# A decoder layer on one core: transposing the retention queries with DVE blocks and SP transfers instead of TensorE

## The chip, the cores and the metric

The kernel runs on one core of one Trainium2 chip. The metric is the device time of one execution in microseconds (us); of several runs the median is taken. The engines are PE (TensorE), DVE (VectorE), ACT (ScalarE), POOL (GpSimd) and SP (SyncE, which here only issues transfers). Semaphores order them; each engine works through its own instruction list in order, so a wait holds up everything that is written behind it on that engine.

## The reference, cut to what matters

One decoder layer over 8 rows (B = 8) of 512 tokens by 512 features, in float32, each of three sublayers followed by a layer norm:

```python
qkv = x @ wqkv.T                                   # 8 heads of 64; q, k get a rotary factor
scores = einsum('bhid,bhjd->bhij', q, k) * decay   # causal, decaying with distance: retention
ret = einsum('bhij,bhjd->bhid', scores, v)         # then one mean and variance per head
x = layernorm(x + (mish(x @ wg.T) * norm(ret)) @ wo.T)
x = layernorm(x + softmax(x @ ctx.T / sqrt(512), masked) @ ctx)
x = layernorm(x + relu(x @ w_up + b_up + lora) @ w_down + b_down + lora)   # 4-bit weights, FF = 2048
```

The change lies in the first line's way to the second: the queries of each row have to be turned from token-major to feature-major before the scores.

## The kernel before

A float32 product is made of three matmuls on high and low parts (`split3`). Retention is done for all rows first (`retention_phase`), then the other two sublayers (`ffn_rows`). The change lies in the first phase alone.

**Parts.** Each engine runs `part(b, ret, proj, more)` for b = -1 (projections of row 0 only), b = 0 to 6 (retention of row b and, woven into it, the projections of row b + 1) and b = 7 (retention only). b = 1 to 5 are a hardware loop. "Part 1" below is b = 1. `more` is false from b = 6 on.

**Order in a part with both, on PE.** First four passes p = 0 to 3: scores of head pair p (`scores`; p = 0 was done at the end of the part before), the q and k projection of token chunk p of the next row (`project_qk`), head statistics ("ST"), `retention(b, p)`. Then a list written out by hand, `THEN_BOTH`: gate projections ("G", 0 to 3), value projections ("V"), the low-rank products of the stock ("L", see below), and the transposes ("T", t) with t even for queries and odd for keys, t // 2 the head pair. Then `project_out` for four chunks with the state products, and `scores(b + 1, 0)`.

**Transposes.** `transpose_qk(b, t)` makes four PE transposes of 128x128 out of `qk_tok` into one of two PSUM tiles `psc` (L905); ACT copies the tile into `q_T` or `k_T` (L1159), and PE waits for that copy (`t_read`) before it reuses the tile.

**Rotation.** DVE (`rotate`, L1262 to L1266) and POOL (L1493, L1498) turn the projection of a chunk into `qk_tok`, and POOL's last operation counts up `rot_done`.

**PSUM tiles of the list.** The items G, V, ST and L share two tiles `pas` in turn. Item n may start when ACT has read item n - 2 (`pas_read`); so L 2 waits until ACT has read G 3.

**The stock.** Beside retention the kernel dequantizes 28 weight tiles, four "turns" per part. ACT's turn, at the place of "L" in its list: copy the low-rank product (L569), split the next factors (L550), and make the high part of the tile before (`hi`, L587). `hi` waits until that tile's predecessor has been stored in HBM and landed. POOL splits (L557), makes the low part (`lo`, L591) and adds (L582). SP's turn issues, each with its own wait: the factor load (`load_lora`, L542), the code load (`load_q`, L532), two scale loads (`load_s`, L537), and the store of the tile before (`store`, L546).

**SP's order in a part.** The load of the next row but one into `x_raw` (1 MB, L793) first, then the store and load of `x_tok`, then the four turns. In part 6 the first load is that of the first row of the next phase (`load_x1`). ACT splits `x_raw` into `x_h` at the end of the list (L1210), DVE into `x_l` between the residuals.

In `ffn_rows` the same job as the change's is already done in another way: DVE transposes 32x32 blocks of four 128x512 chunks (`blocks`, L372) and SP places them by 16 transfers of 64 KB (`place`, L243).

Of the kernel before, what the change touches and what calls it, by code (L numbers as in the profile page):

```python
# [25 lines left out]
ACT = mybir.ActivationFunctionType  # L26
AX = mybir.AxisListType

B, S, D = 8, 512, 512
P = 128  # L30
NH, HD, ROT = 8, 64, 32
NC = S // P
NK = D // P
NP = NH // 2
# [8 lines left out]
Q = 32  # L43
# [6 lines left out]
             ("V", 2), ("L", 1), ("G", 3), ("V", 3), ("L", 2), ("L", 3)]  # L50
PASS_RET = [("ST", p) for p in range(NP)]

THEN_BOTH = [("G", 0), ("V", 0), ("ST", 3), ("T", 0), ("T", 1), ("G", 1), ("T", 2), ("V", 1), ("L", 0), ("T", 3),
             ("G", 2), ("T", 4), ("V", 2), ("L", 1), ("T", 5), ("G", 3), ("T", 6), ("V", 3), ("L", 2), ("T", 7)]
THEN_PROJ = [("G", 3), ("V", 0), ("T", 0), ("T", 1), ("V", 1), ("T", 2), ("T", 3), ("V", 2), ("T", 4), ("T", 5),
             ("V", 3), ("T", 6), ("T", 7)]
THEN_RET = [("ST", 3)]
# [607 lines left out]
def retention_phase(nc, sh, xT, x, ctxT, ctx_in, mask, wqkT, wvgT, woT, gnw, gnb, tab, consts, x1s, qs, ss, ls, wsc):  # L665
    with ExitStack() as stack:
# [6 lines left out]
        sem = sh.sem  # L673
# [37 lines left out]
        w_hi, w_lo = sem("w_hi"), sem("w_lo")  # L711
        xs_hi, xs_lo = sem("xs_hi"), sem("xs_lo")
        init = sem("init")
        qk_done, v_done, g_done, t_done, s_done = map(sem, ("qk_done", "v_done", "g_done", "t_done", "s_done"))
        sc_done, r_done, st_done = map(sem, ("sc_done", "r_done", "st_done"))
        o_done, o_read, pas_read, lnrs_done, x1_done = sh.o_done, sh.o_read, sh.pas_read, sh.lnrs_done, sh.x1_done
# [10 lines left out]
        def run(eng, part, start=0):  # L727

            part(-1, False, True, True)
            for b in range(start):  # L730
                part(b, True, True, True)
            with eng.Fori(start, B - 2) as b:
                part(b, True, True, True)
            part(B - 2, True, True, False)
            part(B - 1, True, False, False)

        def sync(sp):
            for k in range(NK):
                rows = slice(k * P, (k + 1) * P)
                sp.dma_start(qk_tok[:, k, :, :, :].rearrange("p a h d -> p (a h d)"), wqkT[rows, :]).then_inc(wx_in[k], 16)  # L740
                sp.dma_start(x_raw[:, k, :], xT[0, rows, :]).then_inc(wx_in[k], 16)
            sp.dma_start(tab_s[:, :, :], tab).then_inc(const_in, 16)
            sp.dma_start(cst[:, :], consts).then_inc(const_in, 16)
            for e in range(2):
                for n, g in enumerate((gnw, gnb)):
                    src = g[e:e + 1, :].to_broadcast([HD, NP])
                    sp.dma_start(gn_s[e * HD:(e + 1) * HD, n, :], src).then_inc(const_in, 16)
            wvg = wvgT.rearrange("(k p) n -> p k n", p=P)
            sp.dma_start(gate[:, :, :], wvg[:, :, D:2 * D]).then_inc(wg_in, 16)
            sp.dma_start(sc_T[:, :, :, :].rearrange("p a c q -> p a (c q)"),  # L750
                         woT.rearrange("(k p) n -> p k n", p=P)).then_inc(wo_in, 16)
            sp.dma_start(v_tok[:, :, :], wvg[:, :, 0:D]).then_inc(wv_in, 16)

            for n in range(NP - 1):
                stock.load_s(sp, n, n)
            stock.load_lora(sp, 0)
            stock.load_q(sp, 0)

            def part(b, ret, proj, more):
                def turn(i):  # L760
                    n = stock.at(b, i)
                    left = (NP if more else 0) + NP - 1 - i
                    if left >= 2:
                        stock.load_lora(sp, n + 2)
                        stock.load_q(sp, n + 2)
                    if left >= 3:
                        stock.load_s(sp, n + 3, (i + 3) % NP)
                    if not (isinstance(n, int) and n == 0):
                        stock.store(sp, n - 1)

                def context_ahead():
                    sp.wait_ge(t_done, 2 * NP * B)
                    sp.wait_ge(s_done, (NC - 1) * B)
                    memory.load_context(sp, 0, ctxT, ctx_in, mask)

                def weights_ahead():
                    sp.wait_ge(g_done, NP * B)
                    sp.wait_ge(v_done, NC * B)
                    sp.wait_ge(stock.stored, 16 * NF)
                    for k in range(NK):  # L780
                        for a, w in enumerate((w1_h, w1_l)):
                            sp.dma_start(w[:, k, :].rearrange("p (f c) -> p f c", f=4).bitcast(F32),
                                         wsc[4 * k:4 * k + 4, a].rearrange("f p c -> p f c")).then_inc(up_in, 16)

                if more:

                    if ret:
                        sp.wait_ge(xs_hi, NK * (b + 1))
                        sp.wait_ge(xs_lo, NK * (b + 1))
                    else:  # L790
                        sp.wait_ge(first_hi, NK)
                        sp.wait_ge(first_xlo, NK)
                    sp.dma_start(x_raw[:, :, :], xT[b + 2].rearrange("(k p) t -> p k t", p=P)).then_inc(x_in, 16)  # L793
                if proj and not more:
                    sp.wait_ge(xs_hi, NK * (b + 1))
                    sp.wait_ge(xs_lo, NK * (b + 1))
                    memory.load_x1(sp, 0, x1s)
                if not proj:
                    stock.store(sp, NB - 1)
                if ret and not (isinstance(b, int) and b == 0):  # L800
                    sp.wait_ge(x1_done, b)
                    sp.dma_start(x1s[b - 1].rearrange("(c p) n -> p c n", p=P), x_tok[:, :, :]).then_inc(x1_out, 16)
                    sp.wait_ge(x1_out, 16 * b)
                if ret:
                    sp.dma_start(x_tok[:, :, :], x[b].rearrange("(c p) n -> p c n", p=P)).then_inc(xtok_in, 16)
                if not ret:
                    stock.load_lora(sp, 1)
                    stock.load_q(sp, 1)
                elif proj:
                    for i in range(NP):  # L810
                        if not more and i == NP - 1:
                            context_ahead()
                        turn(i)
                    if not more:
                        weights_ahead()
            part(-1, False, True, True)
            part(0, True, True, True)
            with sp.Fori(1, B - 2) as b:
                part(b, True, True, True)
            part(B - 2, True, True, False)  # L820
            part(B - 1, True, False, False)

        def tensor(pe):
# [68 lines left out]

            def transpose_qk(b, t):

                if t == 0:
                    pe.wait_ge(rot_done, NC * (b + 1))
                    pe.wait_ge(qk_read, NC * (b + 1))
                    if isinstance(b, int) and b == 0:
                        pe.wait_ge(const_in, 16 * 6)
                if t >= 2:  # L900
                    pe.wait_ge(t_read, 2 * NP * b + t - 1)
                p = t // 2
                for c in range(NC):
                    src = qk_tok[:, c, t % 2, 2 * p:2 * p + 2, :].rearrange("p h d -> p (h d)")
                    last = nc.tensor.transpose(psc[t % 2][:, c, :], src, ident)  # L905
                last.then_inc(t_done, 1)

            def chunk_state(b, c, v3):
# [13 lines left out]
            def scores(b, p):  # L922

                if p == 0:
                    pe.wait_ge(t_read, 2 * NP * (b + 1))
                else:
                    pe.wait_ge(sc_read, NH * b + 2 * p)
                for c in range(NC):
# [152 lines left out]
        def scalar(act):  # L1081
# [69 lines left out]
            def part(b, ret, proj, more):  # L1151
                order = pass_order(ret, proj)

                def stage(what, i):
                    r = b + 1
                    if what == "T":
                        dst = (q_T, k_T)[i % 2]
                        act.wait_ge(t_done, 2 * NP * r + i + 1)
                        nc.scalar.activation(dst[:, i // 2, :], psc[i % 2][:, :, :], ACT.Copy).then_inc(t_read, 1)  # L1159
                        return  # L1160
                    bank = pas[order.index((what, i)) % 2]
                    if what == "ST":
# [59 lines left out]
        def vector(dve):  # L1222
# [32 lines left out]
            def rotate(b, c, qk=acc[:, :, :]):  # L1255
# [8 lines left out]
                nc.vector.tensor_tensor(rot_b[:, :, :, 1:ROT:2], ps[:, :, :, 0:ROT:2], sn[:, :, :, 1:ROT:2], ALU.mult)  # L1264
                dc = dec[:, c, :].rearrange("p (a h) -> p a h", a=2).unsqueeze(3).to_broadcast([P, 2, NH, HD - ROT])
                nc.vector.tensor_tensor(qk_tok[:, c, :, :, ROT:HD], ps[:, :, :, ROT:HD], dc, ALU.mult).then_inc(qk_read, 1)  # L1266

            def pair_moments(b, p, link):
                dve.wait_ge(r_done, NP * b + p + 1)
# [142 lines left out]
            def part(b, ret, proj, more):  # L1412
# [14 lines left out]
                for p in range(NP):  # L1427
                    if ret and p:
                        mask_scores(b, 2 * p)
                        mask_scores(b, 2 * p + 1)  # L1430
                        pair_variance(b, p - 1, link, st(p - 1))
                    if proj and ret:
                        rotate(b + 1, p)
                    if ret:
# [3 lines left out]
                        if p:  # L1438
                            gated(b, p - 1, link)
                if ret:  # L1440
                    pair_variance(b, NP - 1, link, st(NP - 1))
                    pair_affine(b, NP - 1, link)
                    finish_gate(b + 1, 0, link)
# [569 lines left out]
```

## Time and profile before

| | |
|---|---|
| median of 3 runs | 1400.85 us (1399.35 to 1404.27) |
| the profiled execution, its own time | 1399.87 us |
| its span, first to last instruction | 1398.1 us |
| mean granted TensorE clock | 0.993 |
| PE / DVE / ACT / POOL busy | 1365.4 / 849.2 / 476.9 / 291.5 us |

The span is that of one profiled execution; 1.8 us of its own time lie around it. Busy times are unions of an engine's instructions, and matmuls are pipelined: two starts lie closer together than one lasts. A row of the timeline gives the start, the time of the group, the engine, the line, the operation with its output and input, the count, and in brackets the idle time of the engine ahead of it with what ended it. Part 1 runs from about 140 to 216 us, part 2 from about 216 to 292 us.

### The profile page before, as it was taken

The page shows a single profiled execution, that of the slowest core. Times are in us where ns is not written, and L with a number is a line of the kernel's source. Part 1 is how long each engine was busy: PE and PEld are TensorE (multiplying, and loading weights), DVE is VectorE, ACT ScalarE, POOL GpSimd, SP SyncE. Part 2 cuts the span into 40 slices and gives each one's busy share as a digit, 9 for nine tenths or more (in the row PEclk, how much of TensorE's full clock was granted, in tenths as well). Part 3 has the DMA queues.
Part 4 walks back from the last instruction along what each step waited for, and adds up shares of the span by engine and source line. Part 5 has one row for each costly group of instructions (what it writes and reads, how often), then busy time and mean ns, then how long its engine had stood idle before and what let it go on. Part 6 is the DMA issues. An engine that isn't in the chain of part 4 may idle for free.

```text
span 1398.1 us, 19875 instructions
## 1 busy us (share of the span) xinstructions
PE 1365.4 (98%) x6976; PEld 1120.4 (80%) x6976; DVE 849.2 (61%) x1560; ACT 476.9 (34%) x825; POOL 291.5 (21%) x276
## 2 busy tenths in 40 slices
PE   8899999999999999979899999999999999999998
PEld 6788888888888888857688888888888888888886
DVE  4779787878788787985354445454543544545413
ACT  4416161524334252534323322233233222332221
POOL 3233443343435244433310000000000000000000
PEclk9999999999999999989999999999999999999999
DMA  8013324141413334287503113023031130230100
GB/s 261 8 67 94 126 81 153 59 145 66 133 65 126 107 108 127 80 310 245 161 6 97 31 31 92 9 41 91 10 91 30 30 94 7 45 87 13 48 0 30
DMA packets 177379, 119.03 MB, mean 85 GB/s; under 512 B 128320, under 2 KB 128448, under 8 KB 177344
## 3 DMA queue, kind: packets, MB, share of 16 engines
q1 hardware_dynamic: 177344, 118.57, 28.7%
q8 instruction: 21, 0.34, 0.1%
q14 instruction: 14, 0.11, 0.0%
HBM read 72.40 MB, written 31.46 MB: 74 GB/s over the span
## 4 chain that ended last, share of the span: by engine, by line
PE 89%; DVE 3%; ACT 2%; DMA 2%; issue 1%; POOL 1%; SPq 1%; POOLq 0%; DVEq 0%; ACTq 0%
PE pup L1677 8%; PE pup L1679 8%; PE pup L1678 8%; PE pdn L1677 8%; PE pdn L1679 8%; PE pdn L1678 8%; PE acc L825 4%; PE pas L825 4%; PE acc L826 4%; PE acc L827 4%; PE pas L827 3%; PE pas L826 3%; PE psc L932 2%; PE pret L954 2%; PE pret L825 2%; PE pret L827 2%
## 5 line engine op out<-in xcount | busy, mean ns | idle before, releaser
L1829 DVE TENSOR_TENSOR hid_l<-hid,hid_h 128x512 fp32r<-128x512 f32 x120 | 84.0, 700 | 324.1 <-ACT hid_h L1778 323.9
L1777 ACT ACTIVATE hid<-pup,bup_s 128x512 f32<-128x512 f32 x128 | 88.2, 689 | 491.6 <-PE pup L1679 491.6
L1677 PE MATMUL pup<-x_h,w_h 128*128 128x512 f32 x512 | 203.9, 398 | 0.0
L1679 PE MATMUL pup<-x_l,w_h 128*128 128x512 f32 x512 | 202.1, 395 | 0.0
L1678 PE MATMUL pup<-x_h,w_l 128*128 128x512 f32 x512 | 200.1, 391 | 0.0
L1679 PE MATMUL pdn<-wd,hid_h 128*128 128x512 f32 x480 | 188.4, 392 | 0.0
L1677 PE MATMUL pdn<-wd,hid_h 128*128 128x512 f32 x480 | 188.3, 392 | 0.0
L1678 PE MATMUL pdn<-wd,hid_l 128*128 128x512 f32 x480 | 188.1, 392 | 0.0
L1679 PEld LDWEIGHTS pup<-x_l,w_h 128*128 128x128 f32 x512 | 96.5, 188 | 22.6
L1678 PEld LDWEIGHTS pup<-x_h,w_l 128*128 128x128 f32 x512 | 96.9, 189 | 21.3
L1677 PEld LDWEIGHTS pup<-x_h,w_h 128*128 128x128 f32 x512 | 96.6, 189 | 20.2 <-issue 0.4
L1313 DVE RECIPROCAL sc_T<-sc_T 128x512 f32<-128x512 f32 x32 | 107.1, 3346 | 9.4 <-ACT sc_T L1182 9.3
L1678 PEld LDWEIGHTS pdn<-wd,hid_l 128*128 128x128 f32 x480 | 90.1, 188 | 20.6
L1679 PEld LDWEIGHTS pdn<-wd,hid_h 128*128 128x128 f32 x480 | 90.1, 188 | 20.4
L1677 PEld LDWEIGHTS pdn<-wd,hid_h 128*128 128x128 f32 x480 | 90.2, 188 | 20.1
L825 PE MATMUL acc<-w_h,x_h 128*128 128x512 f32 x224 | 90.7, 405 | 1.2 <-DVE state L1327 1.2
L826 PE MATMUL acc<-w_h,x_l 128*128 128x512 f32 x224 | 87.7, 392 | 0.0
L827 PE MATMUL acc<-w_l,x_h 128*128 128x512 f32 x224 | 87.3, 390 | 0.0
L1956 POOL TENSOR_TENSOR m_rs<-m_ve,half 128x4 f32<-128x4 f32 x7 | 7.1, 1011 | 384.7 <-DVE m_ve L454 384.7
L1778 ACT ACTIVATE hid_h<-pup,bup_s 128x512 fp32r<-128x512 f32 x120 | 81.9, 682 | 0.0
L557 POOL TENSOR_TENSOR pc_l_st<-pc_l_raw,pc_l_st 16x128 fp32r<-16x128 f32 (+1 forms) x56 | 49.7, 888 | 99.5 <-ACT pc_l_st L550 96.4
L1101 ACT ACTIVATE y_t<-pret,ab_b,ab 128x512 f32<-128x512 f32 x32 | 24.8, 775 | 93.8 <-DVE ab_b L1286 93.8
(237 smaller groups left out, 2624.2 us busy)
## 6 DMA issues: line engine op xcount, KB each, us to landing
w_scratch<-pc_hl SPq DMA_DIRECT2D x28, 512.0 KB, 3.6
x_l<-x_blocks SPq DMA_DIRECT2D x224, 64.0 KB, 2.1
x_tok<-in_x SPq DMA_DIRECT2D x8, 1024.0 KB, 5.2
x_scratch<-x_tok SPq DMA_DIRECT2D x8, 1024.0 KB, 10.8
x_raw<-x_scratch SPq DMA_DIRECT2D x8, 1024.0 KB, 5.6
out<-z_out SPq DMA_DIRECT2D x30, 256.0 KB, 2.0
pc_w<-in_ss SPq DMA_DIRECT2D x56, 128.0 KB, 2.9
pc_q<-in_qs SPq DMA_DIRECT2D x28, 256.0 KB, 2.8
```

The lines of the kernel that those rows point to most:

```text
L557: self.nc.gpsimd.tensor_tensor(self.l_st[rows, cols], self.l_raw[rows, cols], self.l_st[rows, cols].bitcast(F32), ALU.subtract).then_inc(s ...
L825: nc.tensor.matmul(dst, lh, rh, start=first, stop=False)
L826: nc.tensor.matmul(dst, ll, rh, start=False, stop=False)
L827: return nc.tensor.matmul(dst, lh, rl, start=False, stop=last)
L932: mm = nc.tensor.matmul(psc[e][:, c, :], k_T[rows, p, ts], q_T[rows, p, ts], start=True, stop=True)
L1313: link(nc.vector.reciprocal(tmp, tmp))
L1677: nc.tensor.matmul(dst, lh, rh, start=first, stop=False)
L1678: nc.tensor.matmul(dst, ll, rh, start=False, stop=False)
L1679: return nc.tensor.matmul(dst, lh, rl, start=False, stop=last)
L1777: nc.scalar.activation(hid[:, f % 2, :], pup[f % 2][:, :], ACT.Relu, bias=bup_s[:, f:f + 1])
L1778: nc.scalar.activation(hid_slot(f, held == 2)[0], pup[f % 2][:, :], ACT.Relu, bias=bup_s[:, f:f + 1]).then_inc(hid_done, 1)
L1829: return nc.vector.tensor_tensor(dst, a, hi.bitcast(F32), ALU.subtract)
```

## The change

For rows 1 to 7 the queries are no longer transposed by PE. `block_q`, new on DVE, transposes the 32x32 blocks of one chunk of queries into `x_raw`, which is free once the row's own input has been split; it runs after the masks of passes 1 to 3 for chunks 0 to 2, and after the last pass for chunk 3. SP's new `place_q` copies the blocks to `q_T` by 16 transfers of 64 KB: 12 of them ahead of turn 0, four inside turn 0 behind its factor load. The load into `x_raw` (`load_rows`) moves behind turn 0 and waits for all 16 transfers. T 0, 2, 4 and 6 leave `THEN_BOTH`, and the ACT copies with them; the keys alternate between the `psc` tiles. Row 0 stays as it was.

```diff
-THEN_BOTH = [("G", 0), ("V", 0), ("ST", 3), ("T", 0), ("T", 1), ("G", 1), ("T", 2), ("V", 1), ("L", 0), ("T", 3),
-             ("G", 2), ("T", 4), ("V", 2), ("L", 1), ("T", 5), ("G", 3), ("T", 6), ("V", 3), ("L", 2), ("T", 7)]
+THEN_BOTH = [("G", 0), ("V", 0), ("ST", 3), ("T", 1), ("G", 1), ("V", 1), ("L", 0), ("T", 3), ("G", 2), ("V", 2),
+             ("L", 1), ("T", 5), ("G", 3), ("V", 3), ("L", 2), ("T", 7)]
...
                     if left >= 2:
                         stock.load_lora(sp, n + 2)
+                        if i == 0:
+                            place_q(range(P // Q - 1, P // Q))
                         stock.load_q(sp, n + 2)
...
+                def load_rows():
+                    if not ret:
                         sp.wait_ge(first_hi, NK)
                         sp.wait_ge(first_xlo, NK)
+                    else:
+                        sp.wait_ge(qt_in, 16 * 16 * (b + 1))
+                    if more:
+                        sp.dma_start(x_raw[:, :, :], xT[b + 2].rearrange("(k p) t -> p k t", p=P)).then_inc(x_in, 16)
+                    else:
+                        memory.load_x1(sp, 0, x1s)
...
+                def place_q(groups):
+                    sp.wait_ge(qb_done, NC * (b + 1))
+                    sp.wait_ge(r_done, NP * (b + 1))
+                    for g in groups:
+                        for j in range(P // Q):
+                            dst = q_T[j * Q:(j + 1) * Q, :, :].rearrange("p k (c g t) -> p (k c) g t", c=NC, g=P // Q)
+                            blk = x_raw[g * Q:(g + 1) * Q, j, :].rearrange("p (n t) -> p n t", t=Q)
+                            sp.dma_start(dst[:, :, g, :], blk).then_inc(qt_in, 16)
...
                 elif proj:
-                    for i in range(NP):
+                    place_q(range(P // Q - 1))
+                    turn(0)
+                    load_rows()
+                    for i in range(1, NP):
...
+            def block_q(b, c):
+                dve.wait_ge(rot_done, NC * b + c + 1)
...
+                src = qk_tok[:, c, 0, :, :].rearrange("p h d -> p (h d)").rearrange("p (k j t) -> p k j t", k=NK, j=P // Q)
+                dst = x_raw[:, :, :].rearrange("p j (k c t) -> p k j c t", k=NK, c=NC)
+                nc.vector.transpose(dst[:, :, :, c, :], src).then_inc(qb_done, 1)
...
                         mask_scores(b, 2 * p + 1)
+                        block_q(b + 1, p - 1)
                         pair_variance(b, p - 1, link, st(p - 1))
...
                 if ret:
+                    block_q(b + 1, NC - 1)
                     pair_variance(b, NP - 1, link, st(NP - 1))
```

`scores(b, 0)` on PE gains a wait for the 16 transfers (`qt_in`).

## Rows read from the trace of the kernel before

**Rows 1.** The page: busy times, and the chain's shares by engine.
```profile
PE 1365.4 (98%) x6976; PEld 1120.4 (80%) x6976; DVE 849.2 (61%) x1560; ACT 476.9 (34%) x825; POOL 291.5 (21%) x276
...
PE 89%; DVE 3%; ACT 2%; DMA 2%; issue 1%; POOL 1%; SPq 1%; POOLq 0%; DVEq 0%; ACTq 0%
```
**Rows 2.** Busy time by engine in the list and output stretch of part 1.
```profile
174.80:216.30 41.50, 41.34 (x219) 34.19 (x220) 36.35 (x46) 25.39 (x47) 16.50 (x15) 1.00 0.28 91
```
**Rows 3.** Timeline of PE: transposes and what follows, L 2 (L563), next part.
```profile
180.02 1.07 PE L905 MATMUL psc<-cst,qk_tok 128*128 128x128 f32 x8
180.84 0.47 PE L825 MATMUL pas<-x_h,w_h 128*128 128x512 f32 x1
...
183.70 0.60 PE L905 MATMUL psc<-cst,qk_tok 128*128 128x128 f32 x4
184.05 0.47 PE L825 MATMUL pas<-w_h,x_h 128*128 128x512 f32 x1
...
200.86 0.39 PE L563 MATMUL pas<-pc_l_st 80*128 80x512 f32 x1
...
255.80 1.07 PE L905 MATMUL psc<-cst,qk_tok 128*128 128x128 f32 x8
```
**Rows 4.** Timeline of DVE in part 1, and the first rotation of part 2.
```profile
172.81 0.22 DVE L1278 SCALAR_TENSOR_TENSOR ab<-hm 128x1 f32<-128x1 f32 x1 [0.67 <-ACT hm L1115]
...
178.97 0.69 DVE L1224 TENSOR_TENSOR y_l<-y_t,y_h 128x512 fp32r<-128x512 f32 x1
180.77 0.22 DVE L1278 SCALAR_TENSOR_TENSOR ab<-hm 128x1 f32<-128x1 f32 x1 [1.10 <-ACT hm L1115]
...
201.15 3.35 DVE L1313 RECIPROCAL sc_T<-sc_T 128x512 f32<-128x512 f32 x1 [2.19 <-ACT sc_T L1182]
...
222.40 0.69 DVE L1262 TENSOR_TENSOR rot_a<-acc,tab_s 128x512 f32<-128x512 f32 x1 [2.16 <-PE acc L827]
```
**Rows 5.** Timeline of POOL: the last rotation of part 1.
```profile
176.63 1.05 POOL L1498 TENSOR_TENSOR qk_tok<-rot_a,tab_s 128x512 f32<-128x512 f32 x1
```
**Rows 6.** Timeline of DVE in the second phase: four chunks of blocks.
```profile
769.65 2.48 DVE L372 STREAM_TRANSPOSE x_blocks<-x_raw 128x512 f32<-128x512 f32 x4
```
**Rows 7.** Timeline of SP in the second phase: placing, first two rows.
```profile
675.83 12.53 SPq L243 DMA_DIRECT2D x_l<-x_blocks  x16
...
772.16 10.76 SPq L243 DMA_DIRECT2D x_l<-x_blocks  x16
```
**Rows 8.** The page: transfers, size of each, median us from issue to landing.
```profile
w_scratch<-pc_hl SPq DMA_DIRECT2D x28, 512.0 KB, 3.6
x_l<-x_blocks SPq DMA_DIRECT2D x224, 64.0 KB, 2.1
...
x_raw<-in_xT SPq DMA_DIRECT2D x7, 1024.0 KB, 8.8
```
**Rows 9.** Timeline of SP: turn 0 of part 1, and the store of part 2's.
```profile
191.20 0.34 SPq L542 DMA_DIRECT2D pc_l_raw<-in_ls  x1
191.76 0.35 SPq L532 DMA_DIRECT2D pc_q<-in_qs  x1
192.99 1.22 SPq L537 DMA_DIRECT2D pc_w<-in_ss  x2
194.40 0.43 SPq L546 DMA_DIRECT2D w_scratch<-pc_hl  x1
...
269.87 0.43 SPq L546 DMA_DIRECT2D w_scratch<-pc_hl  x1
```
**Rows 10.** Timeline of ACT: turn 1 of part 1, its `x_h`, turn 1 of part 2.
```profile
197.84 0.63 ACT L587 ACTIVATE pc_hl<-pc_w 128x512 fp32r<-128x512 f32 x1 [1.99 <-DMA w_scratch<-pc_hl]
...
199.34 0.60 ACT L1178 ACTIVATE gate<-pas 128x512 f32<-128x512 f32 x1
...
206.30 2.18 ACT L1210 ACTIVATE x_h<-x_raw 128x512 fp32r<-128x512 f32 x4
...
273.24 0.63 ACT L587 ACTIVATE pc_hl<-pc_w 128x512 fp32r<-128x512 f32 x1 [1.61 <-DMA w_scratch<-pc_hl]
```

More of the change, by code:

```diff
@@ L713, in retention_phase @@
         init = sem("init")
+        qb_done, qt_in = sem("qb_done"), sem("qt_in")
         qk_done, v_done, g_done, t_done, s_done = map(sem, ("qk_done", "v_done", "g_done", "t_done", "s_done"))
@@ L735, in run, with t_base, t_count @@
             part(B - 1, True, False, False)
+        def t_base(r):
+            return 0 if isinstance(r, int) and r == 0 else NP * (r + 1)
+        def t_count(r, t):
+            return t if isinstance(r, int) and r == 0 else t_base(r) + t // 2
         def sync(sp):
@@ L771, in context_ahead @@
                 def context_ahead():
-                    sp.wait_ge(t_done, 2 * NP * B)
+                    sp.wait_ge(t_done, t_base(B))
                     sp.wait_ge(s_done, (NC - 1) * B)
@@ L783, in weights_ahead @@
                                          wsc[4 * k:4 * k + 4, a].rearrange("f p c -> p f c")).then_inc(up_in, 16)
[L785 to L790, printed above, removed]
+                def load_rows():
+                    if not ret:
                         sp.wait_ge(first_hi, NK)
                         sp.wait_ge(first_xlo, NK)
[L793 to L797, printed above, removed]
+                    else:
[12 more added lines that the diff above has]
+                            sp.dma_start(dst[:, :, g, :], blk).then_inc(qt_in, 16)
+                if not ret:
+                    load_rows()
                 if not proj:
@@ L809, in part @@
                 elif proj:
-                    for i in range(NP):
+                    place_q(range(P // Q - 1))
+                    turn(0)
+                    load_rows()
+                    for i in range(1, NP):
                         if not more and i == NP - 1:
@@ L893, in transpose_qk @@
             def transpose_qk(b, t):
-                if t == 0:
+                if t < 2 and (t == 0 or not (isinstance(b, int) and b == 0)):
                     pe.wait_ge(rot_done, NC * (b + 1))
@@ L899, in transpose_qk @@
                         pe.wait_ge(const_in, 16 * 6)
-                if t >= 2:
-                    pe.wait_ge(t_read, 2 * NP * b + t - 1)
+                half = isinstance(b, int) and b == 0
+                slot = t % 2 if half else t // 2 % 2
+                if t >= (2 if half else 4):
+                    pe.wait_ge(t_read, t_count(b, t) - 1)
                 p = t // 2
@@ L904, in transpose_qk @@
                     src = qk_tok[:, c, t % 2, 2 * p:2 * p + 2, :].rearrange("p h d -> p (h d)")
-                    last = nc.tensor.transpose(psc[t % 2][:, c, :], src, ident)
+                    last = nc.tensor.transpose(psc[slot][:, c, :], src, ident)
                 last.then_inc(t_done, 1)
@@ L924, in scores @@
                 if p == 0:
-                    pe.wait_ge(t_read, 2 * NP * (b + 1))
+                    pe.wait_ge(t_read, t_base(b + 1))
+                    if not (isinstance(b, int) and b == 0):
+                        pe.wait_ge(qt_in, 16 * 16 * b)
                 else:
@@ L1157, in stage @@
                         dst = (q_T, k_T)[i % 2]
-                        act.wait_ge(t_done, 2 * NP * r + i + 1)
-                        nc.scalar.activation(dst[:, i // 2, :], psc[i % 2][:, :, :], ACT.Copy).then_inc(t_read, 1)
+                        act.wait_ge(t_done, t_count(r, i) + 1)
+                        slot = i // 2 % 2 if ret else i % 2
+                        nc.scalar.activation(dst[:, i // 2, :], psc[slot][:, :, :], ACT.Copy).then_inc(t_read, 1)
                         return
@@ L1266, in rotate @@
                 nc.vector.tensor_tensor(qk_tok[:, c, :, :, ROT:HD], ps[:, :, :, ROT:HD], dc, ALU.mult).then_inc(qk_read, 1)
+            def block_q(b, c):
+                dve.wait_ge(rot_done, NC * b + c + 1)
+                if c == 0:
+                    dve.wait_ge(xs_lo, NK * (b - 1))
+                    dve.wait_ge(xs_hi, NK * (b - 1))
+                src = qk_tok[:, c, 0, :, :].rearrange("p h d -> p (h d)").rearrange("p (k j t) -> p k j t", k=NK, j=P // Q)
+                dst = x_raw[:, :, :].rearrange("p j (k c t) -> p k j c t", k=NK, c=NC)
+                nc.vector.transpose(dst[:, :, :, c, :], src).then_inc(qb_done, 1)
             def pair_moments(b, p, link):
```

## The prediction, made before the changed kernel was run

> **What bounds the kernel now.** I read the page first: PE is busy for 98% of the span and holds 89% of the chain that ended last [rows 1]. Then the busy time of one stretch, from the last retention product of part 1 to the scores of the next row: PE works 41.34 of 41.50 us there [rows 2]. Then PE's own timeline: each part repeats the one before it 75.78 us later (255.80 - 180.02) with the same spacing inside [rows 3], so parts 1 to 5 are set by PE, and a us taken from PE's list is a us of the kernel as long as nothing else ends later. Last I read DVE, SP and ACT in the same stretch, since the work goes from PE to them; the reader is to see there who stands idle, before what, and how long [rows 4, 9, 10].
>
> **PE: what is removed.** In each of parts 0 to 6 the sixteen transposes of T 0, 2, 4, 6 go. A group of four takes 0.35 us from its start to the next instruction's (183.70 to 184.05), and eight, T 0 and T 1 together, 0.82 (180.02 to 180.84) [rows 3]. So T 0 is worth 0.41 and the three others 0.35 each: 1.46 us per part, 10.2 us in seven parts if nothing takes it back. Per transpose that is 0.09 us. The Trainium skill (VectorE: DVE Perf Modes, The three transpose paths) gives 390 ns for a 128x128 bf16 transpose on TensorE; by that figure the sum would be an estimated 6.2 us a part and 43.7 us in all, and the spacing in this trace says otherwise.
>
> **ACT: what is removed.** Four copies of a PSUM tile per part. ACT is not the bound as such, but one of these copies stands ahead of the turn-0 work; I count it below as a small help.
>
> **DVE: what is added.** Four block transposes per part. The same instruction on the same shape takes 2.48 us for four back to back, so 0.60 to 0.67 each [rows 6]. Chunks 0 to 2 stand between a mask and an operation that waits for ACT's head statistics; DVE sits idle there for 0.67 us (ending at 172.81) [rows 4]. They fit, with nothing to spare. Chunk 3 stands behind the last low part (start 178.97) and ahead of the next wait of 1.10 us (ending at 180.77) [rows 4]; its other condition, POOL's last rotation, is met at 177.68 [rows 5]. I take nothing for all four, with that idle time as cover; without it they cost 4 x 0.65 = 2.6 us a part on DVE. The blocks are then complete at about 180.3 in part 1's clock.
>
> **SP: twelve transfers.** SP has nothing to do until the factor load of turn 0 at 191.20 [rows 9]. In the second phase 16 transfers of the same shape take 10.76 us of issuing, 0.67 each, and once 12.53, 0.78 each [rows 7]. Twelve run from 180.3 to 188.4 (189.7 at the slow pace). They delay nothing.
>
> **SP: four transfers inside turn 0, the step that decides.** The factor load waits for POOL's split, that for ACT's, that for PE's L 0. Those come earlier by the two transposes ahead of them (0.41 + 0.35) and the spared copy; I take 0.85, so the factor load goes out at 190.35 and SP is free at 190.7. The four placements take 2.7 us: 193.5 with a tenth for the repeated waits. The code load follows with the gap it has now (0.22) and 0.35: 194.05. The scale loads no longer wait for POOL; a gap of 0.2 and 1.22: 195.47. The store then goes out at 195.65, after the 0.19 it shows now [rows 9]. Before, it went out at 194.40 in part 1 and at 194.09 in part 2 (269.87 - 75.78) [rows 9]. It is late by 1.25 and 1.56.
>
> Who waits for that store? ACT's `hi` of turn 1: it starts at 197.84 and 197.46 (273.24 - 75.78) after an idle time that the store's landing ended [rows 10]. Behind `hi` on ACT stand the key copy T 5 and the reads of G 3. G 3's PSUM tile is free when its second read ends, 2.10 us after `hi` starts (199.34 + 0.60 - 197.84) [rows 10]. PE's L 2 needs that tile. Now L 2 starts at 200.86 [rows 3], 0.92 and 1.30 us after the tile came free: no wait. After the change PE would come to L 2 at 199.40, but the tile comes free 1.25 to 1.56 later than now. So L 2 starts at 0.33 or 0.26 us **later than before**: the whole 1.46 of the part is spent waiting there. What follows L 2 (T 7, the outputs, the state) runs on at PE's pace.
>
> I add something for the 1 MB load of `x_raw`: it used to go out at the start of a part and now goes out about half a us behind this store. In company such a load takes 8.8 us to land, the store 3.6 [rows 8]. That the store is slowed is bounded by nothing below and by half a us above; I take 0.1. So a part of the loop costs +0.4 us. Its ends: all gaps that I put between SP's issues at zero (0.5 less) gives late by 0.75 and -0.2 a part; the slow pace of 0.78 (0.45 more) and half a us of crowding give late by 2.2 and +1.3 a part.
>
> **What else lies behind it.** DVE's last reciprocal waits for ACT's G 3 and moves with it by 1.25 to 1.56, behind a wait of 2.19 now; the next wait that DVE has, 2.16 before the first rotation of part 2, takes that up [rows 4]. The `x_raw` load goes out at about 196.3 and lands by 205.1 if it takes 8.8 us; ACT wants it at 206.30 and now later [rows 8, 10]. The queries land by about 195.6 (2.1 after the last issue [rows 8]); the scores that need them stand at the end of the stretch that ends at 216.30 [rows 2]: some 20 us of cover.
>
> **Sum.** Part 0 has no tile to store in turn 0, so nothing holds ACT there: -1.46. Parts 1 to 5: 5 x 0.4 = +2.0. Part 6 goes the same way outside the loop, where SP's gaps are shorter: 0. Together +0.5 us. From 1399.87, the profiled execution's own time, this gives 1400.4; the median of the runs lies 0.98 above that execution, so 1401.4. With the ends for six parts the sum is -2.6 to +6.3, and the likeliest case spans 1398 to 1407. I call a change within 0.3%, 4.2 us, the same, which is about what a measurement of this kernel can tell from none.
>
> **Rivals.**
> 1. *The full gain.* If `hi` did not hold L 2, all seven parts keep 1.46: -10.2, 1390.6. For it: PE is the bound everywhere, and all the rest has cover. Against: the store would have to go out half a us earlier than now, and four placements stand ahead of it. A partial gain of over 4.2 needs it late by no more than 0.6. Chance 0.12.
> 2. *Slower, by the 1 MB load behind the store.* If it shares the transfer engines with the store from the start, the landing goes from 3.6 toward 5.5 us, halfway to the 8.8 that the load itself takes in company [rows 8]; each of six parts then loses some 2 us more: 6 x 2.3 - 1.46 = +12.3, 1413.7. It decides from about 0.6 us of delay at the landing (six parts at 0.94 make 4.2 after the 1.46). The same side is reached if the factor load of turn 1 lands late behind that load and ACT's second turn slips. The Trainium skill (DMA: Bandwidth & Descriptors, HWDGE ordering) says that each transfer engine takes descriptors in ring order; by that rule the store, issued first, is served first. Chance 0.18.
> 3. *DVE becomes the bound in the passes.* If a block transpose takes twice its time there, 0.65 more in three passes of seven parts is +13.7 on DVE, and PE waits for the rotation. Against: it is idle where they are put, and the measured price fits into that idle time. Chance 0.05.
> 4. *The queries come late and the scores wait.* Needs 20 us of delay. Chance under 0.01. The skill's 390 ns for a PE transpose likewise: a gain of some 43 us, under 0.01.
>
> **How the numbers follow.** The forecast holds 0.64: 1401.4. Faster: rival 1 and a remainder, 0.13. Slower: rivals 2 and 3, 0.23. The range leaves out the full gain (about 1 in 10) and the upper half of rivals 2 and 3 (about 1 in 10): 1394 to 1409.
>
> **What the profile after would show.** 112 transposes fewer and PE's L 0 about 0.76 earlier in a part. Twelve placements from about 180.3 on in part 1, ahead of the factor load, then four behind it. The store of turn 0 late by 1.2 to 1.6 us, ACT's `hi` of turn 1 idle for it, and a new wait of PE ahead of L 2 for ACT's read of G 3, of some 1.5 to 2 us, in each of parts 1 to 5. DVE's idle 0.67 in the passes filled. Wrong would be: no wait at L 2 (then the gain stands), a store that lands much later than 3.6 us after its issue, a new wait of DVE or PE for `x_raw` or the rotation.

## The result, and the profile after

The changed kernel takes 1418.38 us (median of 4 runs, 1416.94 to 1419.65); the kernel before took 1400.10 beside it (4 runs, 1397.94 to 1404.27). The ratio is 1.0125, with a 95% interval of 1.0109 to 1.0142: slower by 1.25%, some 18 us, well beyond the 0.3% that count as no change, and above the forecast's range. The profiled execution took 1416.94 us, with a span of 1415.1 (1398.1 before) and a mean granted clock of 0.987 (0.993).

The page after: the busy times, and the chain by engine.
```profile
PE 1361.9 (96%) x6864; PEld 1115.0 (79%) x6864; DVE 858.6 (61%) x1588; ACT 463.9 (33%) x797; POOL 290.9 (21%) x276
...
PE 81%; DVE 5%; DMA 4%; ACT 3%; issue 3%; SPq 3%; POOL 2%; POOLq 0%; ACTq 0%; DVEq 0%
```
Against [rows 1] PE has the 112 transposes less, DVE the 28 blocks more, ACT the 28 copies less. But PE's busy time fell by 3.5 us only, not by 10, and its share of the chain fell from 89% to 81%: DVE, the transfers, SP and ACT each hold more of it than before.

Next the waits of the kernel after, all engines (us in total, times, longest us). The first line has its like before, 27.3 us in 15 waits of at most 3.1; the other two had none.
```profile
ACT pc_hl L587 <- DMA w_scratch<-pc_hl: 49.9, 17, 5.5
...
ACT pc_l_st L550 <- DMA pc_l_raw<-in_ls: 19.9, 7, 4.2
...
PE pas L563 <- ACT gate L1208: 16.0, 6, 3.0
```
PE's L 2 waits six times, once in each of parts 1 to 6, for ACT's read of G 3. That is the wait that the prediction named. To follow it, SP in part 1: its twelve placements ahead of turn 0, then turn 0 with the four.
```profile
180.35 8.06 SPq L816 DMA_DIRECT2D q_T<-x_raw  x12
190.85 0.35 SPq L542 DMA_DIRECT2D pc_l_raw<-in_ls  x1
191.30 2.60 SPq L816 DMA_DIRECT2D q_T<-x_raw  x4
194.09 0.47 SPq L532 DMA_DIRECT2D pc_q<-in_qs  x1
194.76 1.25 SPq L537 DMA_DIRECT2D pc_w<-in_ss  x2
196.21 0.43 SPq L546 DMA_DIRECT2D w_scratch<-pc_hl  x1
196.92 0.38 SPq L804 DMA_DIRECT2D x_raw<-in_xT  x1
```
The store goes out at 196.21 (194.40 before [rows 9]). Its landing ends ACT's wait, here on ACT, also in part 1:
```profile
199.82 0.63 ACT L587 ACTIVATE pc_hl<-pc_w 128x512 fp32r<-128x512 f32 x1 [5.04 <-DMA w_scratch<-pc_hl]
...
201.31 0.60 ACT L1208 ACTIVATE gate<-pas 128x512 f32<-128x512 f32 x1
```
G 3's second read ends at 201.31 + 0.60 = 201.91 (199.94 before [rows 10]). PE, with L 0 and L 2 of part 1, then L 2 of part 2 and what it runs behind it:
```profile
186.35 0.39 PE L563 MATMUL pas<-pc_l_st 80*128 80x512 f32 x1
...
202.05 0.50 PE L563 MATMUL pas<-pc_l_st 80*128 80x512 f32 x1 [2.58 <-ACT gate L1208]
...
279.30 0.66 PE L563 MATMUL pas<-pc_l_st 80*128 80x512 f32 x1 [2.81 <-ACT gate L1208]
...
281.04 0.63 PE L851 MATMUL pret<-wo_h,y_l 128*128 128x512 f32 x1
281.46 0.63 PE L852 MATMUL pret<-wo_l,y_h 128*128 128x512 f32 x1
...
283.27 0.40 PE L851 MATMUL pret<-wo_h,y_l 128*128 128x512 f32 x1
283.51 0.39 PE L852 MATMUL pret<-wo_l,y_h 128*128 128x512 f32 x1
```
L 2 starts at 202.05 instead of 200.86 [rows 3]. In part 2 something comes on top: the matmuls behind the wait take 0.63 us and start 0.42 apart; from 283.27 the same two lines take 0.40 and start 0.24 apart. The windows of these stretches say why: stretch, us, busy time of PE, PEld, DVE, ACT and POOL with instructions, granted clock, share of the transfer engines, GB/s. The first two are the wait and the stretch behind it in part 1, the other three the same in part 2, and what follows.
```profile
199.40:202.05 2.65, 0.07 (x2) 0.01 (x1) 0.00 (x0) 2.23 (x5) 1.45 (x2) 1.00 0.81 197
202.05:205.00 2.95, 2.95 (x15) 2.49 (x16) 1.88 (x1) 1.98 (x4) 1.05 (x1) 1.00 1.02 305
...
276.40:279.30 2.90, 0.10 (x2) 0.01 (x1) 0.00 (x0) 2.23 (x5) 1.45 (x2) 1.00 0.87 289
279.30:283.00 3.70, 3.70 (x11) 3.08 (x12) 2.63 (x1) 1.98 (x4) 1.04 (x1) 0.54 0.93 258
283.00:287.00 4.00, 4.00 (x23) 3.42 (x22) 3.70 (x5) 1.46 (x3) 1.73 (x2) 1.00 0.34 124
```
In part 2 the granted clock behind the wait is 0.54 of full for 3.7 us, so mostly the lower of its two levels (1.2 of 2.4 GHz); PE does 11 instructions there, in the next 4.0 us 23. In part 1, after a wait shorter by 0.23, it stays at 1.00.

Where the time went, from the starts of L 0, L 2 and L 3 (line 563 of PE in both kernels), in us:

| | part 0 | 1 | 2 | 3 | 4 | 5 | 6 |
|---|---|---|---|---|---|---|---|
| L 0 to L 2, before | 13.98 | 13.98 | 13.98 | 13.98 | 13.98 | 13.98 | 13.98 |
| after | 12.95 | 15.70 | 15.92 | 16.14 | 15.72 | 15.61 | 15.64 |
| L 2 to L 3, before | 10.69 | 10.69 | 10.69 | 10.69 | 10.69 | 10.69 | 17.36 |
| after | 10.70 | 10.79 | 12.38 | 12.19 | 12.25 | 12.32 | 18.95 |
| L 3 to the next L 0, before | 51.11 | 51.11 | 51.11 | 51.11 | 51.11 | 51.11 | |
| after | 51.35 | 50.54 | 50.53 | 50.53 | 50.54 | 50.54 | |

The stretch up to L 2 grew by 10.85 us in parts 1 to 6 and gave 1.03 back in part 0; the stretch from L 2 to L 3, which holds the fallen clock, grew by 8.07, of that 7.97 in parts 2 to 6; the rest gave back 2.6. Together +15.3 us of the span's +17.0; the other 1.7 lie ahead of part 0 and behind part 6's L 3.

### The profile page after: what moved, and what is told of

Its sections match the earlier page's. It is cut to its first block, busy times and chain, and to the rows that moved or that the text cites. A ratio compares the mean times of both kernels' runs of the same rounds, so it can differ in the third digit from the quotient of the medians.

```text
span 1415.1 us, 19790 instructions
## 1 busy us (share of the span) xinstructions
PE 1361.9 (96%) x6864; PEld 1115.0 (79%) x6864; DVE 858.6 (61%) x1588; ACT 463.9 (33%) x797; POOL 290.9 (21%) x276
## 4 chain that ended last, share of the span: by engine, by line
PE 81%; DVE 5%; DMA 4%; ACT 3%; issue 3%; SPq 3%; POOL 2%; POOLq 0%; ACTq 0%; DVEq 0%
PE pup L1719 8%; PE pup L1721 8%; PE pup L1720 8%; PE pdn L1719 8%; PE pdn L1721 8%; PE pdn L1720 8%; PE acc L850 4%; PE acc L851 4%; PE acc L852 4%; PE psc L961 2%; PE pret L983 2%; DMA w_scratch<-pc_hl 2%; PE pret L850 2%; PE pret L851 2%; PE pret L852 2%
## 5 line engine op out<-in xcount | busy, mean ns | idle before, releaser
L1719 PE MATMUL pdn<-wd,hid_h 128*128 128x512 f32 x480 | 188.4, 392 | 0.0
L1719 PEld LDWEIGHTS pup<-x_h,w_h 128*128 128x128 f32 x512 | 96.8, 189 | 19.9
L557 POOL TENSOR_TENSOR pc_l_st<-pc_l_raw,pc_l_st 16x128 fp32r<-16x128 f32 (+1 forms) x56 | 52.9, 944 | 110.6 <-ACT pc_l_st L550 107.5
L850 PE MATMUL pret<-wo_h,y_h 128*128 128x512 f32 x124 | 54.4, 439 | 5.0 <-DVE y_l L1254 4.4
```

Source lines behind the costliest of these rows:

```text
L557: self.nc.gpsimd.tensor_tensor(self.l_st[rows, cols], self.l_raw[rows, cols], self.l_st[rows, cols].bitcast(F32), ALU.subtract).then_inc(s ...
L850: nc.tensor.matmul(dst, lh, rh, start=first, stop=False)
L1719: nc.tensor.matmul(dst, lh, rh, start=first, stop=False)
```

## The experiments

Three theories were put to the test. The **held store**: the four placements in turn 0 keep the store back, and PE pays at L 2. The **clock**: behind such a wait PE runs at the lower level, a second price that goes when PE is kept at work. The **load**: not the store's issue but the 1 MB load right behind it slows what lands there (rival 2). The expectations call the first two together theory S and the load theory C; a price of the clock adds to that of the held store, while the load would stand in its place.

### All sixteen placements ahead of turn 0

```diff
                         stock.load_lora(sp, n + 2)
-                        if i == 0:
-                            place_q(range(P // Q - 1, P // Q))
...
-                    place_q(range(P // Q - 1))
+                    place_q(range(P // Q))
```


> All 16 placements go ahead of turn 0's factor load, none behind it; the 1 MB load still follows the store at once. Theory S (the store of turn 0 is held back by the four placements inside the turn, and with it ACT's hi, the read of G 3 and PE's L 2; the clock then falls in the wake of that wait): the placements end near 191.0 in part 1's clock, the factor load goes out then, the store near 193.9 as before the change, hi starts near 197.5, PE waits at L 2 for at most 0.3 us and the clock stays at 1.00; seven parts keep most of 1.46 us, about 1391 us. Theory C (the 1 MB load right behind the store takes the transfer engines from it and from the loads of turn 1): nothing of that changes, the store still lands late and L 2 waits some 2 us; 1412 us or more.

Measured: 1393.90 us, ratio 0.9947 (0.993 to 0.9963). The store of turn 0 in part 1, ACT's `hi` behind it, and PE's L 2:
```profile
190.49 0.43 SPq L546 DMA_DIRECT2D w_scratch<-pc_hl  x1
```
```profile
194.03 0.63 ACT L587 ACTIVATE pc_hl<-pc_w 128x512 fp32r<-128x512 f32 x1 [2.46 <-DMA w_scratch<-pc_hl]
```
```profile
196.26 0.49 PE L563 MATMUL pas<-pc_l_st 80*128 80x512 f32 x1 [0.27 <-ACT gate L1206]
```
The loss has turned into a gain by four transfers' place alone, though the 1 MB load is still right behind the store. L 2's waits are 0.27 to 0.90 us, the clock behind them stays at 1.00, and L 2 to L 3 is back at 10.7 to 10.8 in parts 0 to 5 (17.46 in part 6). The gain is 3 us short of the 1391 expected: the waits left at L 2 come to 3.2 us.

### The four placements behind the store

```diff
                     if left >= 2:
                         stock.load_lora(sp, n + 2)
-                        if i == 0:
-                            place_q(range(P // Q - 1, P // Q))
                         stock.load_q(sp, n + 2)
...
                         stock.store(sp, n - 1)
+                    if i == 0:
+                        place_q(range(P // Q - 1, P // Q))
```


> 12 placements ahead of turn 0 as in the change, the last four behind the store of turn 0, the 1 MB load behind them. Theory S: the store goes out near 193.5 in part 1's clock, no wait at L 2, about 1391 us, unless the later 1 MB load (out near 198.5, landed near 205 to 207) holds ACT's split of the rows, which would cost up to 2 us a part. Theory C: the store is now 4 to 5 us ahead of the 1 MB load, so it lands in 3.4 us; also about 1391. This run does not part the two theories, it tells whether the order of SP alone gives the gain back.

Measured: 1399.95 us (10 runs), ratio 0.9984 (0.9973 to 0.9996): the loss is gone, but hardly any gain came, against 1391 expected. L 2 does not wait (one wait of 0.22). PE waits elsewhere, five times, 4.2 us in all. In order SP and ACT in part 1, then DVE and PE in part 2:
```profile
199.38 0.38 SPq L804 DMA_DIRECT2D x_raw<-in_xT  x1
```
```profile
206.01 0.74 ACT L550 ACTIVATE pc_l_st<-pc_l_raw 80x640 fp32r<-80x640 f32 x1 [3.96 <-DMA pc_l_raw<-in_ls]
```
```profile
286.33 0.95 DVE L1254 TENSOR_TENSOR x_l<-x_raw,x_h 128x512 fp32r<-128x512 f32 x1 [1.37 <-ACT x_h L1240]
...
287.90 0.69 DVE L1376 TENSOR_TENSOR x_tok<-pret,x_tok 128x512 f32<-128x512 f32 x1
```
```profile
288.64 0.50 PE L850 MATMUL pret<-wo_h,y_h 128*128 128x512 f32 x1 [1.21 <-DVE x_tok L1376]
```
The 1 MB load must wait for the placements to land, and now goes out at 199.38 (196.92 in the kernel after). The factor load of turn 1 lands late behind it, ACT idles 3.96 us for it, the split of `x_raw` comes late on ACT and then on DVE, and DVE's residual `x_tok` holds PE's projection. The load lands at 205.31, no later than in the kernel after (205.86); but there PE itself, held at L 2, came later and did not wait for `x_tok` in parts 1 to 5. The placements cost something behind the store too, by another way. In part 6 PE also waits 1.79 us for `x_raw`.

### Two of them behind the store, fourteen ahead

```diff
-                    place_q(range(P // Q - 1))
+                    place_q(range(14))
...
-                        if i == 0:
-                            place_q(range(P // Q - 1, P // Q))
...
                         stock.store(sp, n - 1)
+                    if i == 0:
+                        place_q(range(14, 16))
```
(`place_q` counts single pieces here.)

> 14 placements ahead of turn 0, two behind its store, then the 1 MB load. Theory S: the 14 end by 189.8 in part 1's clock, so the factor load is not held at all; the store goes out near 193.3, L 2 does not wait, and the 1 MB load leaves near 197, between the place where it did no harm (195.2, load moved only) and the one where it did (199, four after the store). About 1391 us if it stays harmless, up to 1396 if the factor load of turn 1 behind it holds ACT's second turn so long that DVE's residuals come late. Theory C: the store is clear of the 1 MB load by 3.5 us, so 1391 too.

Measured: 1393.00 us, ratio 0.9939 (0.9922 to 0.9955). The 1 MB load goes out at 195.50, L 2 does not wait, and of the five waits for `x_tok` one is left, 0.81 us. In part 6 PE still waits 0.71 us for `x_raw`.

### The kernel before, with the 1 MB load moved alone

```diff
-                if more:
+                def load_rows():
...
-                    for i in range(NP):
+                    turn(0)
+                    load_rows()
+                    for i in range(1, NP):
                         turn(i)
```


> The kernel before, with the 1 MB load into x_raw moved behind turn 0 and nothing else: no blocks, no placements, queries on PE. Theory S: the store goes out as before and L 2 does not wait; 1400 us, within 3. Theory C: the store lands 1 to 2 us later because of the load behind it, ACT's hi starts at 199 or later, L 2 waits, 1405 to 1412 us.

Measured: 1400.91 us (10 runs), ratio 0.9995 (0.9986 to 1.0005): no change. SP and ACT in part 1:
```profile
194.88 0.41 SPq L546 DMA_DIRECT2D w_scratch<-pc_hl  x1
195.63 0.38 SPq L794 DMA_DIRECT2D x_raw<-in_xT  x1
```
```profile
198.90 0.63 ACT L587 ACTIVATE pc_hl<-pc_w 128x512 fp32r<-128x512 f32 x1 [2.58 <-DMA w_scratch<-pc_hl]
```
From the store's issue to `hi` it is 4.02 us here and 3.44 before (197.84 - 194.40 [rows 9, 10]). So the load does slow the store's landing, by 0.58 us in part 1, but L 2 has slack for that here: parts stay at 75.76 to 75.78. So the load alone does not make the loss; and where L 2 has no such slack, with sixteen ahead, the load stands right behind the store just the same and the loss is gone. The Trainium skill (DMA: Bandwidth & Descriptors, HWDGE ordering) says that each transfer engine consumes descriptors in ring order, though a later one may finish its write first. The 0.58 us show that a load behind a store is not free for it here.

### The wait at L 2 filled with spare transposes

```diff
+                    if ret and (what, n) == ("L", 2) and not (isinstance(b, int) and b == 0):
+                        pe.wait_ge(t_read, t_count(b + 1, 7) - 1)
+                        for _ in range(7):
+                            for c in range(NC):
+                                src = qk_tok[:, c, 1, 0:2, :].rearrange("p h d -> p (h d)")
+                                nc.tensor.transpose(psc[1][:, c, :], src, ident)
                     stage(what, n)
```


> The changed kernel with 28 spare transposes of keys on PE ahead of L 2 in parts 1 to 6, into the psc tile that T 7 overwrites: 2.5 us of work that is used by nothing, in the place of a wait of 2.5 to 3 us. If the fallen clock behind that wait is a cost of its own: the granted clock stays at 1.00 behind L 2, the starts there lie 0.23 apart instead of 0.43, and 1.4 us in each of five parts come back, 1411 us. If the wait alone is the cost and the clock is a by-product that is covered by something later: 1418 us as before, or a little more.

It is the kernel after with 28 transposes more, whose result nobody uses, so that PE works where it waited. They ran in part 0 as well, where nothing waits: that part took 77.26 instead of 75.00, so 2.3 us of the time are theirs. Measured: 1411.70 us, ratio 1.0065 (1.0048 to 1.0082), some 7 us below the kernel after, with more work on PE. The two windows of part 2, the clock third from the right:
```profile
279.30:282.40 3.10, 3.00 (x29) 2.77 (x27) 0.00 (x0) 2.25 (x5) 1.48 (x2) 1.00 0.86 236
282.40:286.00 3.60, 3.60 (x18) 3.02 (x19) 2.55 (x1) 1.96 (x4) 1.03 (x1) 1.00 0.97 278
```
The clock is 1.00 behind L 2, with 18 instructions in 3.6 us, and L 2 to L 3 takes 10.74 to 10.79 in parts 1 to 5, and 18.13 in part 6. That gives back 6.9 of the 7.97 us of parts 2 to 6; of the 1.1 missing 0.8 are in part 6. L 0 to L 2 stays as long as in the kernel after, 15.93 to 16.53: the store is as late (9.88 us behind L 0), and the 28 transposes alone make 15.93 of it in part 0, where nothing is waited for. So what stands behind L 2 starts about as late as in the kernel after, and yet runs at its old pace: what is lost behind L 2 is the clock's. What is lost ahead of L 2 this run can't tell; the runs that move the store do.

### Eight ahead, eight inside turn 0

```diff
-                            place_q(range(P // Q - 1, P // Q))
+                            place_q(range(P // Q - 2, P // Q))
...
-                    place_q(range(P // Q - 1))
+                    place_q(range(P // Q - 2))
```


> Eight placements ahead of turn 0 and eight inside it, in the place of 12 and 4: the suspected cost doubled. Theory S: the store of turn 0 leaves 2.7 us later than with the change, the wait at L 2 grows from 2.5 to 3.0 us to 5.2 to 5.7 in each of six parts, 16 us more, and the clock falls behind it in part 1 too: about 1435 us. Theory C: the number of placements in the turn does not matter beyond the order, and the store again has the 1 MB load right behind it: 1418 us, within 4.

Measured: 1443.54 us, ratio 1.0288 (1.026 to 1.0316), more than the 1435 expected. SP in part 1 and PE in part 2:
```profile
195.31 5.29 SPq L816 DMA_DIRECT2D q_T<-x_raw  x8
...
202.91 0.43 SPq L546 DMA_DIRECT2D w_scratch<-pc_hl  x1
```
```profile
291.94 0.79 PE L563 MATMUL pas<-pc_l_st 80*128 80x512 f32 x1 [5.93 <-ACT gate L1208]
```
Eight placements take 5.29 us where four took 2.60, and L 2 waits 5.2 to 5.9 us, 33.1 in all, where it waited 16.0: twice the dose, twice the wait. L 2 to L 3 is 12.7 to 13.0 in parts 2 to 5 and 13.6 in part 1, where the clock fell too this time (0.50 over the 5.2 us behind L 2). Part 0, which has no store in turn 0, lost as well: PE waits 2.52 us there for DVE's `x_tok`, with a clock of 0.55 over the next 3.8 us, and 0.66 at L 3 for POOL's split, and the part takes 79.48 us (75.00 in the kernel after). That is 4.5 of the 8.5 us above the expected time.

### The store ahead of the code and scale loads

```diff
+                    stores = not (isinstance(n, int) and n == 0)
...
                         stock.load_lora(sp, n + 2)
-                        if i == 0:
-                            place_q(range(P // Q - 1, P // Q))
+                        if i == 0 and stores:
+                            stock.store(sp, n - 1)
...
-                    if not (isinstance(n, int) and n == 0):
+                    if stores and i:
                         stock.store(sp, n - 1)
...
-                    place_q(range(P // Q - 1))
+                    place_q(range(P // Q))
```


> All 16 placements ahead, and in turn 0 the store of the tile before goes out ahead of the code and scale loads. Theory S: the store leaves some 1.5 us earlier than with 16 ahead alone, ACT's hi starts 1.5 us earlier, the 0.3 to 0.9 us that PE still waits at L 2 are gone in all six parts: 3 us less than with 16 ahead, about 1390 to 1391 us. If something else than the store set the remaining wait: 1394 as with 16 ahead alone.

Measured: 1389.91 us, ratio 0.9917 (0.9896 to 0.9938), the best version here. SP, ACT and PE in part 1:
```profile
191.95 0.42 SPq L546 DMA_DIRECT2D w_scratch<-pc_hl  x1
192.57 0.36 SPq L532 DMA_DIRECT2D pc_q<-in_qs  x1
```
```profile
195.94 0.63 ACT L587 ACTIVATE pc_hl<-pc_w 128x512 fp32r<-128x512 f32 x1 [1.45 <-DMA w_scratch<-pc_hl]
```
```profile
198.78 0.39 PE L853 MATMUL pas<-w_l,x_h 128*128 128x512 f32 x1
199.00 0.39 PE L563 MATMUL pas<-pc_l_st 80*128 80x512 f32 x1
```
L 2 follows the matmul ahead of it without a gap, in parts 1 to 6 (0.14 us in part 0). Parts 1 to 4 take 74.18 or 74.19 us, 1.60 less than before.

All kernels in one table, the second column from part 1, all from the profiled execution; the last column runs from L 0 of part 0 to L 3 of part 6.

| kernel | L 0 to the issue of the store | waits at L 2, sum | L 0 to the last L 3 |
|---|---|---|---|
| before | 7.52 | 0 | 486.02 |
| store first | 5.90 | 0 | 475.93 |
| fourteen and two | 7.35 | 0 | 479.94 |
| sixteen ahead | 7.61 | 3.2 | 480.31 |
| four behind the store | 7.36 | 0.2 | 484.93 |
| load moved only | 7.53 | 0 | 486.00 |
| filled wait | 9.88 | 0.4 (filled) | 498.57 |
| after | 9.86 | 16.0 | 501.29 |
| eight and eight | 12.57 | 33.1 | 528.56 |

## Why the prediction was wrong, step by step

- **What PE is freed of: right.** It gave 1.46 us a part and 10.2 in all. Where the store does not hold L 2 (store first) a part gains 1.60, and the way from the first L 0 to the last L 3 10.09. For the sixteen transposes that is 0.10 us each, beside 0.09 from the spacing in [rows 3]. The Trainium skill's 390 ns for one of 128x128 in bf16 (VectorE: DVE Perf Modes, The three transpose paths) is not what these runs gave back.
- **DVE's blocks at nothing: right.** They take 0.70 us each (0.60 to 0.67 was the price). Here chunk 2 of part 1, the operation behind it that had waited 0.67 and now waits for nothing, and chunk 3, behind which 0.49 are left of 1.10 [rows 4]:
```profile
172.11 0.70 DVE L1306 STREAM_TRANSPOSE x_raw<-qk_tok 128x512 f32<-128x512 f32 x1
172.86 0.22 DVE L1318 SCALAR_TENSOR_TENSOR ab<-hm 128x1 f32<-128x1 f32 x1
...
179.62 0.70 DVE L1306 STREAM_TRANSPOSE x_raw<-qk_tok 128x512 f32<-128x512 f32 x1
180.81 0.22 DVE L1318 SCALAR_TENSOR_TENSOR ab<-hm 128x1 f32<-128x1 f32 x1 [0.49 <-ACT hm L1144]
```
  The first chunks of six parts waited 10.9 us in all for POOL's rotation. The prediction had named a new wait of DVE for the rotation as a sign of being wrong; but it lies where DVE was idle before, and nothing on PE waited for it.
- **Twelve placements: right.** From 180.35 to 188.4 in part 1, ahead of the factor load, as worked out (180.3 to 188.4), and they delayed nothing.
- **Four placements inside turn 0: the chain right, its size too small.** Every link is there: store late, `hi` idle, L 2 waiting for the read of G 3. The placements took 2.60 us, as priced. But the factor load went out at 190.85, not 190.35, since PE's L 0 came only 0.53 us earlier (186.88 to 186.35) and not 0.76, and POOL's split took 2.16 us (1.95 before). So the store was late by 1.81 instead of 1.25 in part 1, and L 2 by 1.19 instead of 0.33. The tile comes free 0.73 us later than predicted, 0.56 by the store and 0.17 by its landing (3.61 us, 3.44 before), and PE had no slack left at L 2 to take that up. Over parts 1 to 6 the stretch from L 0 to L 2 grew by 10.85; by the prediction's own times it would have been 5 x 1.2 + 0.8 = 6.8 (L 0 earlier by 0.76, L 2 later by 0.4 in five parts).
- **"What follows L 2 runs on at PE's pace": wrong, the largest miss.** It foresaw a wait of 1.5 to 2 us and gave the stretch behind it nothing. The waits were 2.50 to 3.02 us, and behind five of the six the clock fell, and the stretch behind L 2 grew by 7.97 us. The filled wait, which keeps the clock and little else, gives back 6.9 of these: about half of the 14.8 us between the sum's +0.5 and the measured +15.3. A wait of the size foreseen was not run at L 2; one of 1.79 us in part 6 of the run with four behind the store left the clock at 1.00, so that the wait was longer than foreseen may have its share in this. That there is such a price could have been read beforehand: in part 7 of the kernel before, outside the stretch that changed, PE waits 2.89 us, and soon behind that the clock is at 0.50:
```profile
611.90 0.35 PE L961 MATMUL pas<-mv,cst 128*128 128x2 f32 x2 [2.89 <-DVE mv L1273]
```
```profile
612.70:616.10 3.40, 3.40 (x23) 2.53 (x22) 3.18 (x5) 1.30 (x3) 3.05 (x3) 0.50 1.05 386
```
- **Part 0 and part 6.** Part 0 gave 0.78 of its 1.46; PE waits 0.55 us for DVE's `x_tok` there. Part 6 was to be 0, as SP's gaps are shorter; it lost 3.25, 1.66 ahead of L 2 and 1.59 behind.
- **Rival 2** had the right sign and named the wrong place. (Its 5.5 us is not halfway from 3.6 to 8.8, as it says; that would be 6.2.) The load moved by itself changed nothing, and from the store's issue to `hi` it took 3.61 us in part 1 of the kernel after, 3.44 before. Its second half, the factor load of turn 1 behind that load, is real but off PE's path there: both land 9.2 us after their issue in part 2, below (issue, count, size, us to landing), and ACT idles for it in seven turns, 19.9 us. It comes onto the path where PE no longer waits at L 2 and the load goes out later, as in the run with four behind the store.
```profile
x_raw<-in_xT SPq DMA_DIRECT2D x1, 1024.0 KB, 9.2
...
pc_l_raw<-in_ls SPq DMA_DIRECT2D x1, 200.0 KB, 9.2
```
- **Rival 1, the full gain,** was given the condition that decides: the store half a us earlier than before. In the runs it holds: with the store 7.61 us behind L 0, about the old distance, PE still waits up to 0.90 us at L 2 and half the gain comes; at 7.35, with L 0 itself some half a us earlier than before, it does not wait there; at 5.90 all of the gain comes.
- **Rivals 3 and 4** did not occur: no wait for a block transpose, none for the queries.

What stays open is why the clock fell in five of the six cases and not in part 1, where the wait was 2.58 us; in parts 5 and 6 it fell after 2.50 and 2.52. Shorter waits kept it at 1.00 in these parts: up to 0.90 with the sixteen ahead, and up to 1.21, and 1.79 in part 6, with four behind the store. Nothing between 1.79 and 2.50 was tried there.

## What to carry to other kernels

Work that is moved to an idle queue is cheap where it stands in front of nothing; four transfers of 0.65 us in front of one store cost more than twice what the move saved, and putting them ahead, with the store first, made it a gain of 0.8%. Price a new wait of PE twice: the time it waits, and the time in which PE runs at the lower clock behind it, read from any place of the trace where that happens, as in part 7 here. And in a sum in which a saving and a new delay nearly cancel, take the delay's upper end as seriously as its middle.

## What the runs showed of the hardware

- Waits of 2.5 to 3.0 us between stretches in which PE works without a gap brought the granted clock to 0.54 to 0.59 over the next 3.7 us in each of parts 2 to 6, and the stretch to L 3 grew by 1.5 to 1.7 us; in part 1, behind 2.58 us, the clock stayed at 1.00. 28 transposes in the place of the wait kept it at 1.00 in all six.
- Longer waits were not much dearer: behind 5.2 to 5.9 us, L 2 to L 3 grew by 2.1 to 2.9 us.
- A 200 KB load issued about 0.6 us behind a 1 MB load on the same queue took 8.8 to 10.2 us to land in parts 1 to 5 of the kernel after; in the kernel before, with the 1 MB load elsewhere, the same load took 2.4 to 2.6. So one load's place decides when the next is there.
